# Moving the last batch's row numbers, a weight part and the later experts' look-ups in a cross-attention and expert kernel

### Which function is being tuned?

```python
def gat_layer(x, adj, W, a_self, a_neigh, b):          # per graph, 8 heads of 64
    feat = jnp.einsum('nf,hfo->hno', x, W)
    e = attn_self[:, :, None] + attn_neigh[:, None, :]
    e = jax.nn.leaky_relu(e, 0.2) + MASK_VAL * (1.0 - adj)[None, :, :]   # MASK_VAL = -1e10
    alpha = jax.nn.softmax(e, axis=-1)
    out = jnp.einsum('hnm,hmo->hno', alpha, feat) + b[:, None, :]
    ...
    return jax.nn.elu(out)
...
x = x + xattn(ctx_512, layernorm(x), W0, ..., W1, ...)     # adj is layernorm(x), 4 x 512 x 512
h = layernorm(x).reshape(B, G, 4, 512)                     # expert e takes rows 4g + e
gate, up = split(jnp.einsum('bgeh,ehd->bged', h, gate_up_proj))
x = x + jnp.einsum('bgei,eih->bgeh', silu(gate) * up, down_proj)
```

### What was edited?

On SyncE's list the store of the last batch's row numbers goes ahead of the store of y tile 12. On VectorE's list these row numbers are made ahead of y tiles 12 to 15, the statistics and moments of batch 2 (expert 0) ahead of y tiles 13 and 15, weight part 7 later, and steps of experts 1 and 2 in another order. On GpSimd's list the gather of batch 2 (expert 0) and weight part 4 go ahead of a look-up, batch 2's reciprocal root behind the two look-ups of batch 3, and the first gathers of the third expert (`e` = 2) behind three of its look-ups and behind expert 1's.

```diff
--- before.py
+++ after.py
@@ -767,8 +767,8 @@
             store_y(10)
             store_y(11)
             load_r(8)
+            store_f(3)
             store_y(12)
-            store_f(3)
             store_y(13)
             store_y(14)
             store_y(15)
@@ -903,27 +903,27 @@
             follow(2, 0)
             x2_inverse(0, 1)
             follow(2, 1)
+            gather(2, 0)
+            r_low(4)
             follow(0, 3)
-            gather(2, 0)
-            gather(0, 2)
-            follow(1, 2)
-            r_low(4)
-            x2_inverse(0, 2)
             follow(3, 0)
             follow(3, 1)
-            follow(1, 3)
+            x2_inverse(0, 2)
             gather(3, 0)
             gather(3, 1)
             gather(2, 1)
+            follow(1, 3)
             x2_inverse(0, 3)
+            follow(1, 2)
+            x2_inverse(1, 0)
+            follow(2, 2)
+            follow(3, 2)
+            gather(0, 2)
+            x2_inverse(1, 2)
             gather(1, 2)
-            follow(2, 2)
-            x2_inverse(1, 0)
-            follow(2, 3)
-            follow(3, 2)
-            x2_inverse(1, 2)
             gather(2, 2)
             gather(3, 2)
+            follow(2, 3)
             x2_inverse(2, 0)
             gather(0, 3)
             gather(2, 3)
@@ -1537,48 +1537,48 @@
             turned_low(0, 1)
             find_top(3, 3)
             find_row(3, 3)
+            rows(3)
             y_value(12)
+            x2_stats(0, 2)
             y_value(13)
-            rows(3)
-            x2_stats(0, 2)
+            x2_moments(0, 2)
             y_value(14)
-            x2_moments(0, 2)
+            y_value(15)
             first_inner(0)
-            y_value(15)
             normalize(0, 2)
             r_low(5)
             r_low(6)
             turned_low(0, 2)
             first_inner_low(0)
             first_inner(1)
-            r_low(7)
             x2_stats(0, 3)
             x2_moments(0, 3)
             x2_stats(1, 0)
             x2_stats(1, 1)
             normalize(0, 3)
+            x2_moments(1, 0)
+            x2_moments(1, 1)
+            x2_stats(1, 2)
+            x2_stats(1, 3)
             first_inner_low(1)
-            x2_moments(1, 0)
-            x2_stats(1, 2)
-            x2_moments(1, 1)
-            x2_stats(1, 3)
             x2_moments(1, 2)
-            turned_low(0, 3)
+            x2_moments(1, 3)
             normalize(1, 0)
             normalize(1, 1)
+            first_inner(2)
+            turned_low(0, 3)
             output(0, 0)
-            x2_moments(1, 3)
-            x2_stats(2, 0)
-            x2_moments(2, 0)
-            first_inner(2)
             normalize(1, 2)
             normalize(1, 3)
-            x2_stats(2, 1)
+            r_low(7)
             turned_low(1, 0)
             turned_low(1, 1)
             turned_low(1, 2)
             turned_low(1, 3)
+            x2_stats(2, 0)
             first_inner_low(2)
+            x2_moments(2, 0)
+            x2_stats(2, 1)
             x2_moments(2, 1)
             first_inner(3)
             output(0, 1)
```

### Where does the old version spend its time?

How to read it: one execution, slowest core, us unless ns; L and a number is a source line. 1 busy time by engine, 2 the same in 40 slices (tenths; PEclk the granted TensorE clock), 3 DMA queues, 4 the chain that set the end, 5 groups by cost and what they waited for, 6 DMA issues and landing times.

```text
span 207.9 us, 2694 instructions
## 1 busy us (share of the span) xinstructions
PE 199.5 (96%) x858; PEld 155.9 (75%) x858; DVE 152.9 (74%) x306; ACT 99.7 (48%) x157; POOL 105.3 (51%) x82
## 2 busy tenths in 40 slices
PE   7989999999999999799999999999999999999991
PEld 3448768687788878568888888888888888888870
DVE  0399999979899664689898999986377292861832
ACT  3699999986964725206063126204591323142100
POOL 2000389585985957776665782404940105458200
PEclk9999999999999999999999999999999999999998
DMA  5999939366774932736999676999591547640106
GB/s 173 382 421 406 423 116 238 119 152 202 152 115 147 200 99 33 118 54 186 305 298 355 138 151 188 309 404 264 145 289 61 224 183 214 168 175 0 54 0 210
DMA packets 19810, 40.88 MB, mean 197 GB/s; under 512 B 3280, under 2 KB 7376, under 8 KB 18768
## 3 DMA queue, kind: packets, MB, share of 16 engines
q1 hardware_dynamic: 16688, 36.20, 52.2%
q0 software_dynamic: 2816, 4.20, 13.4%
q10 hardware_dynamic: 288, 0.26, 0.4%
HBM read 30.16 MB, written 8.40 MB: 186 GB/s over the span
## 4 chain that ended last, share of the span: by engine, by line
PE 54%; DMA 16%; DVE 13%; issue 5%; ACT 5%; POOL 5%; POOLq 0%; SPq 0%
PE bank L1765 31%; PE bank L1779 16%; DMA x_sb<-y_table,ff_row 8%; DMA y_table<-val 4%; DMA wide_raw<-in_W_t 3%; PE bank L1726 3%; DVE top L1295 3%; PE bank L1752 3%; DVE found L1299 3%; DVE hexp L1270 2%; DVE val L1289 2%; POOL x_sb L857 2%; ACT hexp L970 1%; POOL ff_row L845 1%; POOL ring L832 1%
## 5 line engine op out<-in xcount | busy, mean ns | idle before, releaser
L1765 PE MATMUL bank<-acts,ring 128*128 128x512 f32 x288 | 66.8, 390 | 0.0
L1765 PEld LDWEIGHTS bank<-acts,ring 128*128 128x128 f32 x288 | 53.9, 188 | 11.3 <-DVE ring L1250 0.2
L1701 PE MATMUL bank<-wide,acts 128*128 128x512 f32 x192 | 48.0, 405 | 0.2 <-DVE acts L1278 0.2
L832 POOL TENSOR_TENSOR ring<-ring_raw,ring 128x1024 fp32r<-128x1024 f32 x13 | 32.8, 2531 | 26.5 <-ACT ring L963 15.4
L1701 PEld LDWEIGHTS bank<-wide,acts 128*128 128x128 f32 x192 | 35.8, 188 | 11.1 <-issue 3.3
L1779 PE MATMUL bank<-ring,wide 128*128 128x512 f32 x144 | 33.7, 390 | 0.0
L857 POOL DMA_INDIRECT x_sb<-y_table,ff_row x16 | 27.0, 1690 | 10.2 <-DVE found L1299 3.7
L963 ACT CAST ring<-ring_raw 128x1024 fp32r<-128x1024 f32 x24 | 25.0, 1051 | 14.7 <-DMA ring_raw<-in_gate_up_t 7.4
L1779 PEld LDWEIGHTS bank<-ring,wide 128*128 128x128 f32 x144 | 27.0, 188 | 5.6
L1726 PE MATMUL bank<-ring,first_xnT 128*128 128x512 f32 x96 | 23.6, 396 | 0.5 <-DVE first_xnT L1332 0.5
L838 POOL TENSOR_TENSOR acts<-hexp,acts 128x512 fp32r<-128x512 f32 x8 | 10.8, 1439 | 22.2 <-ACT acts L987 22.2
(11 more groups left out here) (88 smaller groups left out, 233.0 us busy)
## 6 DMA issues: line engine op xcount, KB each, us to landing
ring_raw<-in_gate_up_t SPq DMA_DIRECT2D x16, 512.0 KB, 7.1
x_sb<-in_x SPq DMA_DIRECT2D x4, 1024.0 KB, 13.3
ring_raw<-in_down_t SPq DMA_DIRECT2D x8, 512.0 KB, 8.4
y_table<-val SPq DMA_DIRECT2D x16, 256.0 KB, 4.1
out<-x_sb SPq DMA_DIRECT2D x16, 256.0 KB, 4.3
val<-in_x SPq DMA_DIRECT2D x4, 1024.0 KB
acts_raw<-blocks SPq DMA_DIRECT2D x32, 64.0 KB, 2.5
ctxT<-in_ctx_t SPq DMA_DIRECT2D x4, 256.0 KB, 7.0
```

What stands on the lines that cost most here:

```text
L832: nc.gpsimd.tensor_tensor(ring[:, r % RING, LO, :], ring_raw[:, r % RING, LO, :], ring[:, r % RING, HI, :].bitcast(F32), ALU.subtract).the ...
L1701: last = nc.tensor.matmul(bank[Y_BANK[n]][:, :], hT[:, b % 2, c, w, t * P:(t + 1) * P], W1p[:, c, v, :], start=False, stop=(c == KC - 1 an ...
L1765: last = nc.tensor.matmul(bank[(UP_BANK if half else GATE_BANK)[KC * e + c]][:, :], ring[:, r % RING, w, col:col + P], xnT[:, (e - 1) % 2, ...
```

### How fast was the old version?

| what | value |
|---|---|
| TensorE matmul busy | 199.5 us, 96% of the span |
| VectorE busy | 152.9 us, 74% |
| ScalarE busy | 99.7 us, 48% |
| GpSimd busy | 105.3 us, 51% |
| GpSimd, one look-up (`follow`) / gather / weight part (`r_low`) | 1064 / 1690 / 2531 ns mean |
| VectorE, one y tile (`y_value`) | 0.59 us steps in the chain |
| gather of batch 3, expert 0 | issued at 79.34 us; its statistics begin at 84.38 |
| store of batch 3's row numbers | issued at 68.39 us; 5.9 us to landing, the longest of the four (shortest 1.4) |

### What did the forecast say?

TensorE was taken as the bound, with only 1.7 us of waits to win from 20 us on. Terms 0.7 - 1.2 - 0.5 gave about -1.0 us, 0.8 counted on: 208.0 us, range 206.9 to 210.0.

### What happened to the run time?

The kernel now needs 2.0% more time.

The changed kernel took 213.17 us (211.20 to 213.59) against 209.19 us for the kernel before; the ratio is 1.0196, 95% interval 1.0116 to 1.0276. So it is about 4 us slower, where 0.8 us less was forecast. The profiled execution took 211.20 us with a span of 209.4 us; it is the quickest of its group, and its span is only 1.5 us longer than before. Medians here count every execution, ratios leave disturbed ones out, so the two need not agree to the last digit.

The account below looks back on a forecast made before the run.

Parts of the forecast that it names:

- Expert 1's later rows, the moved weight part and expert 2's gathers have room on TensorE's side: Later steps of experts 1 and 2: moving them was to make TensorE wait for nothing; no loss entered the sum.
- The gather of batch 3: Expert 0: starts about 3 us earlier, rows come before TensorE wants them; minus 1.2 us and most of 0.5.
- the change can win at most about 1.7 us: TensorE from 20 us on: its only two waits, 1.2 and 0.5 us, bound the gain.
- Batch 2's reciprocal root behind the look-ups: Expert 0, GpSimd: root delayed to 73.0 us, TensorE's transposes to about 74.1 us, plus 0.7 us.
- The row store: Last batch's row numbers, stored ahead of y tile 12 into almost idle DMA engines: lands near 70 us.
- The strongest way to the other side: Row store still takes 5.9 us, transposes come at 77.5 us; plus 4 us, 1.7 come back: 211.1 us.

Follow-up runs that it names:

- the first half of the change: Changed kernel with expert 2's gathers early again and VectorE's later list as before, keeping the reordered steps of expert 0's batches 2 and 3: 206.98 us, ratio 0.9870.

### Why was the prediction wrong?

The main cause of the 4 us (209.19 to 213.17) is that the second half of the change makes work that TensorE needs come late in two places, one behind the other. Expert 2's gathers of batches 0 and 1 were issued 21.6 and 4.8 us later than before, and two low parts of expert 0 (of batch 1's product and of batch 3's transposed rows) stand on VectorE's list behind work of expert 1 that waits for its gathers. Only the first of them made TensorE wait; the runs moved both together. The runs show it as a square of ratios to the kernel before: the change itself had 1.0196, and 1.0086 when it was measured again beside other runs; with only the gathers early 1.0076, with only the two low parts early 1.0176, with both 0.996. So undoing one of the two alone shows nothing that is clear of the second measurement of the change, and undoing both does. With the low parts early, moving the gathers took the ratio from 1.0176 to 0.996 (212.62 to 208.12 us); with the gathers early, moving the low parts took it from 1.0076 to 0.996. The gathers are the larger part as far as these four tell.

Point by point:

- "Expert 1's later rows, the moved weight part and expert 2's gathers have room on TensorE's side": this is the step that failed, and it decided the sign. It put the whole second half of the change at nothing without working it out, and looked at TensorE and not at VectorE, which meets these rows in its list much earlier. In the change's first trace the gather of batch 1 was issued at 91.20 us instead of 86.44, and VectorE waited 1.08 us for it at 100 us, where it hadn't waited. A norm behind it then began while GpSimd worked at a weight part (106.13 to 108.53 us) and took 2.05 us; in the kernel with the gathers early the same norm took 0.54. In all eight traces a norm that begins beside a weight part ends 0.28 to 0.30 us after it, so a step that slides by 1 us can lose 1.5 more. Together, measured from the start of expert 1's first products, VectorE made the low part that TensorE needs at 113 us 2.7 us later than with the gathers early, and TensorE waited 0.28 us there and 0.62 us at 127 us. A third wait, 0.78 us at 150 us, came through ScalarE, which stood for a weight load until 147.31 us (144.70 before); whether the late gathers delayed this load isn't shown, but it is absent, like the other two, with the gathers early. With only the low parts put early, VectorE stood 4.09 us for the gather of batch 1 and TensorE waited 3.3 us in all. In that kernel the gather took 10.0 us from issue to statistics, against 6.0 us for one of expert 1 (81.11 to 87.10 us). What differed that the profile shows is that it ran while the DMA engines were busy to 0.90 to 1.09 of their time (92 to 104 us), with an output, the context and weights under way, right after a stretch (88 to 92 us) in which nothing was moved. By the Trainium skill, "DMA: Bandwidth & Descriptors", section "SWDGE vs HWDGE vs iDMA", transfers issued by GpSimd and by SyncE use the same 16 engines, each of which takes turns between their queues. The trace agrees so far that the gathers stretch when the loads run; no run here took the loads away.

- The gather of batch 3 was to start about 3 us earlier and give back the wait of 1.2 us and most of that of 0.5: right in mechanism. It was issued at 76.58 instead of 79.34 us, and the wait of 1.2 us for batch 3 went. But the gain was met by a new wait of 1.34 us (1.96 in a second profiled execution of the same kernel, called the second trace here) one step later, in the down product of batch 1. Its low part used to come right after batch 3's norm. Now it came after the statistics of expert 1's batches 2 and 3, which waited for a gather until 85.91 us. The forecast passed over this order. With the first half of the change kept alone (GpSimd's later list but for a few steps, and VectorE's, as before), both gains were there: TensorE had a single wait of 1.1 us, and the kernel took 206.98 us against 209.38, ratio 0.987 (0.982 to 0.992). So the step "the change can win at most about 1.7 us" was mis-sized as well: from batch 2's transposes to expert 1's first products TensorE needed 2.6 us less than in the kernel before, 0.9 more than the two waits that were gone. A stop costs it more than the wait alone: behind the wait of 1.2 us, batch 3's transposes were followed by the next product after 0.69 us, and without it after 0.35.

- Batch 2's reciprocal root behind the look-ups was to cost 0.7 us, with the root at 73.0 and the transposes at about 74.1 us. In the first trace the root ran at 72.39 and the transposes at 73.61, 0.2 us later than before; TensorE's wait of 0.83 us there is mostly its own earlier arrival, 0.70 us ahead already at 61 us. In the six other traces that keep this half the waits were 1.07 to 2.35 us and the transposes ran at 73.47 to 74.69 us in five, and at 76.24 in the second trace. In that one the gather of batch 2 was itself issued late (66.86 instead of 63.76 us), its statistics came at 72.35 us, and VectorE then did three y tiles and a product ahead of the norm. So 74.1 us is a fair middle for the transposes, and one execution in seven was 2.1 us later.

- The row store was to land near 70 us, as it is issued into almost idle DMA engines: right for the time, as the look-up started at 70.14 us, 4.4 us ahead of before, but in part by luck. The engines weren't idle: their busy share was 0.40 before from 66 to 68 us, and 1.01 after. The row numbers were ready at 65.56 us, 1.3 us earlier than the 66.9 that were worked out, and the store took 4.0 us, about 1 us longer than was reckoned. The strongest way to the other side, a store that still takes 5.9 us, didn't come (2.7 to 4.0 us in the seven traces with the new order), and wasn't what made the kernel slow.

- A term was missing altogether: the clock. In the second trace TensorE waited 1.96 us up to 91 us, the granted clock of the stretch from 92 to 96 us was 0.57 of full speed, between its two levels of 1.2 and 2.4 GHz, and twelve products took 4.58 instead of 2.97 us. That is 1.6 us on top of the wait. The waits of 2.35 and 1.96 us and this 1.6 us make 5.9; less the 1.7 us that TensorE waited before, 4.2 us, they account for the difference of the spans (211.8 against 207.9 us, 3.9) to a few tenths. All of it was there by expert 1's first products, which began at 103.28 instead of 99.26 us. The Trainium skill, "TensorE: Matmul & The Clock Gate", section "What's actually happening", says that the slow clock is the resting state and that activity lifts it. The trace agrees: from 20 to 205 us the clock fell only behind this pause, with TensorE at work, and was 1.00 again from 96 us on. Another pause of 2.35 us in the same trace left it at 1.00.

A rival, that VectorE's new order as a whole is what costs, fell: with VectorE's later list put back as before and the gathers left late the kernel took 219.01 us, ratio 1.047, as expert 2's first statistics stood ahead of a product of expert 0 and TensorE waited 8.0 us. What the rest of VectorE's new order does by itself stays open: with both causes undone the ratio is 0.996, with the first half of the change alone 0.987, and their traces differ by 0.7 us, 0.5 of it in a wait that both have. That the gain of the first half and the loss of the second simply add wasn't measured with the second half alone. Nor is the size of the loss settled: the change cost 2.0% in one measurement (interval 1.2 to 2.8%) and 0.9% in the other (0.6 to 1.2%).

### What carries over to other kernels?

When an asynchronous transfer is moved back in the list of the engine that issues it, look at the first engine that waits for it and at all that stands behind that wait in its list, not at the engine that uses the data in the end; slack counted at the end was given out already. A gather belongs where the DMA engines are idle, for one issued 5 us later can fall into the next burst of loads; the one here took 10.0 us where another took 6.0. When a step of VectorE slides, look also at what GpSimd does beside it: a norm that came 0.65 us behind the start of a weight part lost 1.5 us. And when two limits stand one behind the other, undoing either shows little or nothing: undo both before calling either harmless.

### What was not expected of the hardware?

Behind a pause of TensorE of 1.96 us the granted clock fell to a mean of 0.57 from 92 to 96 us, while pauses of 1.34, 1.77 and 2.35 us in this kernel and the one with the gathers early left it at 1.00 (the last at 73.9 to 76.2 us of the same trace). This makes up part of the 2.7 us over which the times of the change are spread (210.9 to 213.6 us), not all: an execution of 212.8 us had a mean granted clock of 1.00. A norm on VectorE that began beside a weight part on GpSimd never ended before it: in all eight traces it ended 0.28 to 0.30 us after the weight part, and took 0.55 to 2.05 us for it. And in the kernel with the low parts early a gather of 128 rows took 6.0 us to its statistics at 81 us (81.11 to 87.10) and 10.0 us at 92 us in the same trace, where what differed that the profile shows was the transfers around it.
